# Inverse roots of the last stage as a power on GpSimd instead of ScalarE square roots

### Which function is being tuned?

```python
def _layernorm(x, axis=-1, eps=1e-05):
    m = jnp.mean(x, axis=axis, keepdims=True)
    v = jnp.var(x, axis=axis, keepdims=True)
    return (x - m) / jnp.sqrt(v + eps)

# in the attention layer
msg = Qr * a[..., None]
agg = jax.vmap(lambda m: jax.ops.segment_sum(m, col, num_segments=n))(msg)
h = jnp.transpose(agg, (1, 0, 2)).reshape(n, HEADS * HID)
mu = jnp.mean(h, axis=-1, keepdims=True)
var = jnp.mean((h - mu) ** 2, axis=-1, keepdims=True)
h = (h - mu) / jnp.sqrt(var + EPS) * ln_gamma + ln_beta
h = h * jax.nn.sigmoid(h)
return h @ out_w + out_b

x = _layernorm(x + _L3_gnn_ref(x, edge_index, ...), axis=-1)
```

### What was edited?

In the last stage VectorE writes the variances of both norms into one tile, att_root, where the e variance of a step lies beside the a variance of the step four before. GpSimd raises the eight values of a partition to the power -0.5 in one operation, in place, placed in its order ahead of the scatters of the step six before. VectorE's reciprocals and ScalarE's square roots of this stage are gone, and the order of the parts on ScalarE is another. The fix step has a power for each norm.

```diff
--- before.py
+++ after.py
@@ -376,6 +376,8 @@
         gaps = node_sums[:, :, :, :].rearrange("p b j f -> p (b j f)")[:, 0:2 * J * (T + 1)].rearrange("p (b j c) -> p b j c", b=2, j=J)
         src_row = node_h1[:, 0, :, :].rearrange("p j f -> p (j f)").rearrange("p (b e) -> p b e", b=2)
         past = same_bf[:, :, 0, :]
+        att_root = sb("att_root", [P, 2, 2 * J])
+        neg_half = sb("neg_half", [P, 2 * J])
         open_row = sb("open_row", [P, F])
         fix_acc = sb("fix_acc", [P, ACC_W])
 
@@ -389,6 +391,7 @@
         carried, max_at, fix_in, fix_out_sem = (sem(n) for n in ("carried", "max_at", "fix_in", "fix_out_sem"))
         opened, ones_set = sem("opened"), sem("ones_set")
         fix_ready, dummies_zero = sem("fix_ready"), sem("dummies_zero")
+        rooted = sem("rooted")
 
 
 
@@ -420,8 +423,8 @@
                          rings=dict(own=1, stored=1), quads=dict(quad=J)),
             "nodes4": dict(front=norm("n") + ["n_pre", "n_row"], rings=dict(n_in=1, n_out=1), steps=DENSE_STEPS),
             "att2": dict(front=["msgd"],
-                         back=["accd", "rcp", "rcp2", "pre", "msg0", "tr_a", "cp_a", "mm", "pre2", "newd"]
-                         + norm("e") + norm("a"),
+                         back=["accd", "rcp", "rcp2", "pre", "msg0", "tr_a", "cp_a", "mm", "pre2", "newd",
+                               "e_bn", "e_ve", "e_nm", "a_bn", "a_ve", "a_nm"],
                          rings=dict(qin=1, own=1, dumped=1, scattered=J)),
         }
         sems, counts, flow = {}, {}, {}
@@ -449,6 +452,8 @@
                 flow[layer][n] = Signal(sem(n), 0, per)
         LAYER_NO = {n: i for i, n in enumerate(("msg", "sage1", "sage2", "att2"))}
         FIX = Step(STEPS // 2, 0)
+        A_LAG = 4
+        att_roots = {"e": lambda g: att_root[:, g.b, 0:J], "a": lambda g: att_root[:, g.b, J:2 * J]}
 
         own4 = [rows[:, b, :, :] for rows in (own_rows, own2_rows) for b in range(2)]
         src4 = [rows[:, b, :, :] for rows in (src_rows, sums) for b in range(2)]
@@ -647,6 +652,7 @@
             g_.memset(prev_i[:, :], 0)
             g_.memset(ident[:, :], 0.0)
             g_.memset(ones[:, :], 1.0)
+            g_.memset(neg_half[:, :], -0.5)
             g_.memset(upper[:, :], 1.0)
             g_.memset(lower[:, :], 1.0).then_inc(consts_made, 1)
             pool.wait_ge(consts_made, 1)
@@ -803,8 +809,27 @@
                         in_=new_rows[:, g.b, j, :], in_offset=None,
                         bounds_check=N_NODES - 1, oob_is_err=False).then_inc(L["scattered"].sems[g.b], 16)
 
-            unrolled(pool, (7, scatter_rows))
+            def inverse_roots(i):
+
+                at_e, at_a = i < STEPS, i >= A_LAG
+                if at_e:
+                    wait_done(pool, L["e_ve"], step(i))
+                if at_a:
+                    wait_done(pool, L["a_ve"], step(i - A_LAG))
+                lo, hi = 0 if at_e else J, 2 * J if at_a else J
+                at = att_root[:, i % 2, lo:hi]
+                g_.tensor_tensor(at, at, neg_half[:, lo:hi], ALU.pow).then_inc(rooted, 1)
+
+            for s in range(STEPS + 7):
+                if 0 <= s - 1 < STEPS + A_LAG:
+                    inverse_roots(s - 1)
+                if 0 <= s - 7 < STEPS:
+                    scatter_rows(step(s - 7))
             n = fix_gather(L, x3_table[:, :], fix_read, L["pre2"])
+            for i, k in enumerate("ea"):
+                wait_done(pool, L[f"{k}_ve"], FIX)
+                at = att_root[:, FIX.b, i * J:i * J + 1]
+                g_.tensor_tensor(at, at, neg_half[:, 0:1], ALU.pow).then_inc(rooted, 1)
             fix_scatter(L, out[:, :], fix_out, N_NODES, n, "scattered")
 
 
@@ -1317,14 +1342,11 @@
                 sc.activation(t_a[:, g.b, 0:jn * F], ps[0][g.b][:, 0:jn * F], ACT.Silu, bias=beta_col, scale=gamma_col)\
                     .then_inc(L["cp_a"].sem, 1)
 
-            normed = normed_rows(L, "e", pre, gate, "msg0", None, ("tr_a",))
-            new_x4 = normed_rows(L, "a", ny, new_rows, "newd", "scattered")
-            att_root, x4_root = roots(L, "e"), roots(L, "a")
-            pipeline(act, STEPS, edges((5, x4_root), (1, att_root), (6, new_x4), (2, normed), (3, silu)))
-            att_root(FIX, 1)
+            normed = normed_rows(L, "e", pre, gate, "msg0", None, ("tr_a",), root_of=att_roots["e"])
+            new_x4 = normed_rows(L, "a", ny, new_rows, "newd", "scattered", root_of=att_roots["a"])
+            pipeline(act, STEPS, edges((3, silu), (6, new_x4), (2, normed)))
             normed(FIX, 1)
             silu(FIX, 1)
-            x4_root(FIX, 1)
             new_x4(FIX, 1)
 
 
@@ -1914,7 +1936,11 @@
                                 acc[:, g.b, 0:jn, 0:F].rearrange("p j (h e) -> p j h e", e=HID),
                                 recip[:, g.b, 0:jn, :, None].to_broadcast([P, jn, HEADS, HID]), ALU.mult).then_inc(L["pre"].sem, 1)
                 wait_done(dve, L["pre"], g)
-                moments((L, "e", g, pre, P, jn))
+                rooted_moments("e", g, pre, jn)
+
+            def rooted_moments(k, g, rows, jn):
+                stats(L, k, g, rows, P, jn)
+                variances(L, k, g, P, jn, att_roots[k](g)[:, 0:jn])
 
             def x4_sums(g, jn=J):
                 wait_done(dve, L["mm"], g)
@@ -1928,9 +1954,19 @@
 
             def x4_moments(g, jn=J):
                 wait_done(dve, L["pre2"], g)
-                moments((L, "a", g, ny, P, jn))
-
-            att_shifts, x4_shifts = shifts(L, "e"), shifts(L, "a")
+                rooted_moments("a", g, ny, jn)
+
+            def shifts_rooted(k, lag, fix_at):
+
+                def make(g, jn=J):
+                    if g is FIX:
+                        dve.wait_ge(rooted, fix_at)
+                    else:
+                        dve.wait_ge(rooted, g.index() + (1 + lag))
+                    shift_of(L, k, g, P, jn, att_roots[k](g)[:, 0:jn])
+                return make
+
+            att_shifts, x4_shifts = shifts_rooted("e", 0, STEPS + A_LAG + 1), shifts_rooted("a", A_LAG, STEPS + A_LAG + 2)
             pipeline(dve, STEPS, edges(
                 (6, x4_shifts), (2, att_shifts), (0, attended_sums),
                 (0, running_sum(L, 0, msg, ACC_W)), (4, x4_sums), (0, running_sum(L, 1, msg, ACC_W)), (4, x4_moments),
```

### What did one profiled run look like?

One profiled execution on the slowest core, in us unless ns is written; L12 is line 12 of the kernel. 1 busy time (PEld: TensorE's weight loads), 2 busy tenths in 40 slices (PEclk: granted clock), 3 DMA queues, 4 the chain that ended last, 5 costly groups with the idle time before them and its releaser, 6 DMA issues. The chain is left out here.

```text
span 3613.9 us, 54024 instructions
## 1 busy us (share of the span) xinstructions
PE 1951.0 (54%) x9516; PEld 1490.4 (41%) x9516; DVE 2324.1 (64%) x8807; ACT 2100.9 (58%) x5382; POOL 1934.6 (54%) x1842
## 2 busy tenths in 40 slices
PE   4555555354554545777764665446654655534442
PEld 3555555233333323545442332245553555523332
DVE  5666666676666647777764555346554777688884
ACT  3666666444444436777764666523333666659996
POOL 6666666388888874333324444255544555315554
PEclk8777777677777668988887778867776777755555
DMA  5777777343333337988975888645554767634441
GB/s 163 237 235 236 236 237 238 126 62 63 60 62 62 62 45 278 319 304 318 328 277 197 263 271 269 208 138 183 181 172 132 240 227 236 213 98 131 131 131 59
DMA packets 325293, 670.80 MB, mean 186 GB/s; under 512 B 56388, under 2 KB 115911, under 8 KB 325228
## 3 DMA queue, kind: packets, MB, share of 16 engines
q1 hardware_dynamic: 244716, 554.40, 45.3%
q0 software_dynamic: 80512, 115.76, 14.6%
HBM read 347.18 MB, written 326.96 MB: 187 GB/s over the span
## 5 line engine op out<-in xcount | busy, mean ns | idle before, releaser
L1126 ACT ACTIVATE node_out<-node_in,n_shift,n_root 128x128 f32<-128x128 f32 (+1 forms) x1176 | 466.9, 484 | 0.4 <-DVE n_shift L1457 0.4
L683 POOL DMA_INDIRECT sums<-gat_sums,dst_safe_i x200 | 188.9, 944 | 331.9 <-DVE pre L1743 273.9
L749 POOL DMA_INDIRECT gat_sums<-sums,add_idx x200 | 328.1, 1640 | 67.9 <-issue 59.7
L801 POOL DMA_INDIRECT out_dram<-new_rows,out_index x200 | 199.3, 997 | 263.3 <-ACT new_rows L1126 212.1
L691 POOL DMA_INDIRECT src_rows<-x_table,row_i x208 | 209.7, 1008 | 218.1 <-DVE acc L1493 66.7
L683 POOL DMA_INDIRECT src_rows<-in_x_dram,src_i x200 | 217.2, 1086 | 168.6 <-remote 106.6
L1440 DVE BATCH_NORM_STATS2 n_stats<-node_in 128x6 f32<-128x256 f32 (+1 forms) x784 | 279.4, 419 | 36.6 <-DMA node_in<-y_nodes 23.0
L691 POOL DMA_INDIRECT sums<-x_table,row_i x192 | 190.7, 993 | 182.8 <-DVE acc L1493 73.2
L1135 ACT ACTIVATE t_a<-ps 128x512 f32<-128x512 f32 (+1 forms) x202 | 118.4, 586 | 282.1 <-PE ps L844 109.3
L844 PE MATMUL ps<-ident,msg 128*128 128x128 f32 x602 | 128.6, 351 | 265.2 <-DVE msg L1631 157.8
L683 POOL DMA_INDIRECT own_rows<-x_table,row_i x200 | 196.0, 980 | 69.9 <-issue 56.4
(11 more groups left out here) (343 smaller groups left out, 6905.4 us busy)
## 6 DMA issues: line engine op xcount, KB each, us to landing
own_rows<-x_table SPq DMA_DIRECT2D x300, 256.0 KB
x_table<-node_out SPq DMA_DIRECT2D x144, 512.0 KB
acc_dump<-acc SPq DMA_DIRECT2D x200, 264.0 KB
node_in<-x_table SPq DMA_DIRECT2D x96, 512.0 KB
x_table<-new_rows SPq DMA_DIRECT2D x150, 256.0 KB
gat_sums<-node_x2t SPq DMA_DIRECT2D x49, 528.0 KB
node_sums<-gat_sums SPq DMA_DIRECT2D x48, 528.0 KB
node_in<-in_x_dram SPq DMA_DIRECT2D x48, 512.0 KB
```

Of the source, the lines that this page charges most:

```text
L683: g_.indirect_dma_start(out=to[:, g.b, j, 0:width], out_offset=None, in_=tab, in_offset=bass.IndirectOffsetOnAxis(ap=indices(j), axis=0)). ...
L749: g_.indirect_dma_start(out=gat_sums[:, :], out_offset=bass.IndirectOffsetOnAxis(ap=add_idx[:, g.b, j:j + 1], axis=0), in_=sums[:, g.b, j, ...
L801: g_.indirect_dma_start(out=out[:, :], out_offset=bass.IndirectOffsetOnAxis(ap=at_tile(out_index, g, j), axis=0), in_=new_rows[:, g.b, j, ...
L1126: last = sc.activation(to[0:pn, g.b, j, :], rows[0:pn, g.b, j, 0:F], ACT.Identity, bias=NORM[k][2][0:pn, g.b, j:j + 1], scale=root[0:pn, j ...
```

### What were the times without the change?

| | us |
|---|---|
| median of 3 runs (3611.99 to 3615.61) | 3612.9 |
| the profiled execution's own time | 3615.65 |
| its span in the trace | 3613.9 |

### Faster or slower?

Run time went up by 0.91%.

The changed kernel is slower: its time is 1.0091 of the kernel before, 95% interval 1.0065 to 1.0116. The medians are 3658.1 us and, for the kernel before timed beside it, 3631.3 us; their quotient, 1.0074, lies in that interval. The forecast was 3591 us against 3612.9 us, faster.

What follows compares the result with a forecast made beforehand. With ScalarE relieved, VectorE was to bind the last stage at 1.35 + 5.22 + 0.4 = 6.97 us a step, 0.44 us less, or 22 us over 50 steps: 3591 us against 3612.9 us, range 3576 to 3608.

Steps and rivals of the forecast that it cites:

- The two table loads: On ScalarE in the last stage: 2.57 us of its step, taken out by the change with two square roots of 0.2 us.
- The new step of ScalarE: In the steady part of the last stage ScalarE falls to about 4.4 us a step and no longer binds.
- the old step of the kernel: In the steady part of the last stage a step takes 7.41 us, from 108 scatters, four a step, in 200 us.
- the second bound: Ring from GpSimd's power through scatters, landing, new_rows and att_pre: 13.8 us for two steps, 6.9 each, called close.
- First mis-sized term: the power: GpSimd's power, ahead of four scatters in the last stage, costs about 0.3 us; no row prices it.
- Second mis-sized term: the landing: The last scatter of a step lands 2.3 us after its issue; only then may new_rows be refilled.
- VectorE's own step: VectorE binds the last stage next, at 1.35 + 5.22 + 0.4 = 6.97 us a step, 0.44 us less than before.
- The other side: If the power costs 2 us or more, the ring takes 7.75 us a step, the time 3630 us; slower given 0.09.
- that part: The tail, GpSimd's: about as long as before, less some 0.7 us of a table load ahead of the last activation.

### Why was the prediction wrong?

**The main cause.** The change put GpSimd's power of the current step ahead of the scatters of rows that had long been finished. Those scatters free new_rows, new_rows gates VectorE's att_pre, att_pre stands ahead of the variances of its step, and these gate the power two steps on. This ring takes 16.58 us for two steps, 8.3 us a step, where ScalarE had held the old kernel at 7.5 us. With the power and all other work unchanged and only the scatters moved one place ahead of it in GpSimd's order, a step fell from 8.33 to 7.17 us and the ratio to the kernel before from 1.0091 to 0.9968 (0.9950 to 0.9987).

**What held.** The two table loads of 1.28 us and the square roots did leave ScalarE: its busy share in the steady part of the stage fell from 92% to 48%. The new step of ScalarE was put at 4.4 us, where its busy time less what left it gives 3.9 us and 4.0 us were measured, and the old step of the kernel at 7.41 us, a count of 27 steps in 200 us, where the distance of the steps is 7.49 us; neither decided the outcome. The prediction named this very ring as the second bound, with every link in place. The step that failed is its sum, 0.6 + 3.9 + 2.3 + 1.7 + 5.3 = 13.8 us for two steps (power and handover, scatters, landing of the last one, refill of new_rows, VectorE up to the e variance); the measured links are 1.96, 3.89, 3.83, 1.78 and 5.12 us.

**First mis-sized term: the power.** It was put at about 0.3 us, with a remark that no row priced it. It took 1.67 us on 8 values of each partition. A multiplication of the same shape on the same engine took 0.20 us, so the price is the power's and not that of a small operation on GpSimd. With it in place of the power a step took 7.49 us, 0.84 us less. Of the some 1.7 us by which two steps shrank, 1.11 us came from the earlier start of the scatters, and most of the rest from a shorter landing. The Trainium skill, GPSIMD Engine Reference, "Elementwise — side-by-side cycle accounting", puts an elementwise addition on GpSimd at about twice VectorE's time. The 0.20 us of the multiplication beside VectorE's 0.16 us for its shift of 4 values does not contradict that. Carried over from the addition to a power, that ratio would make it cheap too; the measured 1.67 us decides.

**Second mis-sized term: the landing.** The prediction took 2.3 us from issue to landing. That value came from the only two refills that had to wait for a scatter in the old kernel, both after the main loop, where no other transfer was left. In the steady part of the old kernel the semaphore events of the same trace, the last one of a step's scatters, give a median of 3.0 us. SyncE issues three transfers of 256 to 264 KB in each step there, and in the changed kernel the last scatter landed a median of 3.79 us after its issue where a refill waited for it, and after 2.2 us in the steps between, where the first of the three follows 1.6 us behind it. With one of the three (the load of the q rows) cut to a quarter it landed in 3.12 us, with all three in 2.49 us, and the steps took 8.00 and 7.67 us. With only the other two cut (the dump of acc and the load of own_rows) it stayed at 3.57 us, and the step at 8.10 us. It also fell, to 3.10 us, where a multiplication stood in for the power and the transfers were whole, but shifted against the scatter. With the power kept and the scatters one place earlier, the transfers whole, it was 2.6 us by the semaphore events: how the scatter lies against the transfers moves the landing by over 1 us, and a power behind it does not alone make it late. Whether the power adds a little stays open. The Trainium skill, DMA: Bandwidth & Descriptors, "Issuing engines are not separate DMA queues", says that transfers started by the scalar, sync or gpsimd engine run on the same 16 DMA engines and interleave; these runs agree, since a scatter issued by GpSimd lands 1.3 us sooner when SyncE moves less.

**The smaller miss: VectorE's own step.** It was put at 6.97 us. With a multiplication in place of the power and the dump and own_rows cut to a quarter, so that VectorE set the pace, the steps took 6.99 and 7.49 us in turn, 7.24 us, since every second step has idle time between operations that the sum of one step did not hold, 0.34 us before the shift of the outer norm for one. Even without the ring the gain would have been about 0.3 us a step and not 0.44 us: the variant with the scatters moved forward took 7.17 us a step, 0.32 us less than the kernel before, and gained 15 us in the stage, not 22.

**The other side.** The prediction asked for a power of 2 us or more before the time turned slower, and gave that 0.09. By the prediction's other terms it took less. At a step of 7.5 us the ring had only 15 us to spend, 1.2 us more than the sum of 13.8 us: a power of 1.5 us was enough at a landing of 2.3 us, and at a landing of 3.8 us the sum comes to the old pace with a power of nothing. The bound was called close and then left out of the range. Of the 36 us that the stage grew, 31.6 us lie in the main part and 4.4 us behind it, where four powers of 1.05 us stand between the last scatters; the prediction had put that part at 0.7 us less than before.

### What carries over to other kernels?

When work moves to another engine, write down what stands behind it in that engine's order, follow the buffer that this frees back to the moved work, and add up the ring; it can set the pace while every engine is idle for a quarter of the time or more, and the cure may be one place in the order. Take a DMA's time to landing from the stretch in question, with the other transfers in flight: a value from the drained tail was 1.5 us short here, and 0.7 us short of what the old kernel itself had in its steady part. An operation that no row prices belongs into the range with its worst case, the more so where a second bound lies within 1 us of the first.

### What did the runs show of the hardware?

- GpSimd's power took 0.55 to 0.58 us on one value of each of 128 partitions, 1.05 us on four and 1.67 us on eight; a multiplication took 0.20 us on eight. At the start of the stage all of them took longer (the power 1.33 to 1.46 us on four and up to 2.15 us on eight, the multiplication up to 0.72 us), and in some steps of the variant with the scatters moved forward the power did too (mean 1.84 us on eight); why was not tried.
- The time of an indirect scatter of 128 rows of 512 B from issue to landing went from 2.2 us with nothing else in flight to 3.8 us beside SyncE's three transfers of a step. In that position the q load, which SyncE issued 1.7 us after the scatter, weighed more (0.67 us when cut to a quarter) than the dump and own_rows together (0.22 us), which it had issued about 1.1 and 0.4 us ahead of it; all three cut took off 1.30 us.
